# Second layer norm and router of an RWKV + MoE kernel: logits from the uncentred residual, with a router centred on the chip

### What is the reference?

```python
def _layernorm(x, axis=-1, eps=1e-05):
    m = jnp.mean(x, axis=axis, keepdims=True)
    v = jnp.var(x, axis=axis, keepdims=True)
    return (x - m) / jnp.sqrt(v + eps)

x = x + _L0_attn_ref(_layernorm(x), ...)      # time mix: projections, a scan over tokens, output projection
x = x + _L0_ffn_ref(_layernorm(x), router_w, w1, b1, w2, b2, w3, b3)

def _moe_forward(x, router_w, w1, b1, w2, b2, w3, b3):
    xf = x.reshape(-1, H)
    logits = xf @ router_w
    probs = jax.nn.softmax(logits, axis=-1)
    top_p, top_i = jax.lax.top_k(probs, K)
    combine = jnp.sum(jax.nn.one_hot(top_i, E, dtype=probs.dtype) * top_p[..., None], axis=1)
    out = jnp.zeros_like(xf)
    for e in range(E):
        h = jax.nn.silu(xf @ w1[e] + b1[e]) * (xf @ w2[e] + b2[e])
        y = h @ w3[e] + b3[e]
        out = out + combine[:, e, None] * y
    return out.reshape(B, S, H)
```

### What was edited?

The router is centred once on the chip: a matmul with a matrix of 1/128 gives the mean of each router column on every partition, and DVE subtracts it. Logits of the raw residual with the centred router equal the logits of the normalised rows but for the factor rstd of each token, which is positive and so leaves the choice of experts alone. The transposes and logits therefore read the residual itself; the gates' differences are multiplied by rstd ahead of the exponential. The normalised rows that the expert loop gathers are all written by ACT (before, half of them by DVE), at new places in its program. The PSUM banks of transposes and logits change, the Newton steps of the last two chunks move into DVE's routing, and so do the low parts of the down weights of experts 3 and 4.

```diff
...
@@ -226,7 +228,7 @@
 
 
         ps_T, ps_K, ps_V, ps_O, ps_rank, ps_L = psum[0:6]
-        ps_T2 = (ps_rank, ps_T)
+        ps_T2 = (ps_T, ps_K)
         ps_R = psum[6:8]
 
         pe_rows, pe_y = psum[0], psum[7]
@@ -385,6 +387,7 @@
                             pattern=[[0, P]], channel_multiplier=-1).then_inc(pool_step, 1)
             pool.wait_ge(pool_step, 16)
             g.engine_nop().then_inc(consts_ready, 1)
+            g.memset(sel_tmp[:], 1.0 / P).then_inc(mean_ready, 1)
             g.memset(bias[:].bitcast(f32), 0.0).then_inc(pool_step, 1)
             pool.wait_ge(pool_step, 17)
             g.memset(xl[96:P].bitcast(f32), 0.0).then_inc(pool_step, 1)
@@ -538,20 +541,19 @@
             def second_rows(c):
 
                 act.wait_ge(nmr_ready, 4 + c)
+                act.wait_ge(xnT_psum, NC)
                 for t in range(c * CT, (c + 1) * CT):
                     a.activation(xn[:, c, t % CT], xs[:, t], ACT.Identity, bias=nmr[:, NT + t:NT + t + 1],
                                  scale=rstd[:, NT + t:NT + t + 1]).then_inc(xn2_ready[c], 1)
+                act.wait_ge(xn2_ready[c], CT)
+                act.dma_start(xn2_d.rearrange("(n p) c -> p n c", p=P)[:, c * CT:(c + 1) * CT], xn[:, c])\
+                   .then_inc(xn2_out[c], 16)
 
             def second_columns(c):
                 act.wait_ge(xn2T_psum, c + 1)
                 if c >= 2:
                     act.wait_ge(logits_psum, c - 1)
                 a.activation(xn2T[:, c % 2], ps_T2[c % 2][:], ACT.Copy).then_inc(xn2T_ready, 1)
-                act.wait_ge(xn2_ready[c], CT)
-                act.dma_start(xn2_d.rearrange("(n p) c -> p n c", p=P)[:, c * CT:(c + 1) * CT], xn[:, c])\
-                   .then_inc(xn2_out[c], 16)
-
-
 
             inverse_root_guess(0)
             token_rows(0)
@@ -624,24 +626,26 @@
             weights_lo(9)
             normaliser_logarithm(3)
             weights_lo(10)
+            second_columns(0)
             output_scale(3)
+            second_columns(1)
             weights_hi(11)
             second_rows(0)
             weights_lo(11)
             down_weights_hi(4)
+            second_columns(2)
+            inverse_root_guess(5)
+            second_columns(3)
+            inverse_root_guess(6)
             second_rows(1)
-            inverse_root_guess(5)
-            second_columns(0)
-            second_columns(1)
             down_weights_hi(5)
-            inverse_root_guess(6)
-            second_columns(2)
-            second_columns(3)
             weights_hi(12)
             weights_lo(12)
+            second_rows(2)
             down_weights_hi(6)
             weights_hi(13)
-            act.wait_ge(gate_log, 3)
+            second_rows(3)
+            act.wait_ge(gate_log, 4)
             a.activation(pr[:], pr[:], ACT.Exp).then_inc(exp_ready, 1)
             weights_lo(13)
             down_weights_hi(7)
@@ -836,16 +840,6 @@
             def second_statistics(c):
                 dve.wait_ge(x2_ready, c + 1)
                 statistics(3 + c)
-
-            def second_rows(c):
-
-                dve.wait_ge(nmr_ready, 4 + c)
-                dve.wait_ge(xnT_psum, NC)
-                for t in range(c * CT, (c + 1) * CT):
-                    v.tensor_scalar(xn[:, c, t % CT], xs[:, t], rstd[:, NT + t:NT + t + 1],
-                                    nmr[:, NT + t:NT + t + 1], ALU.mult, ALU.add).then_inc(xn2_ready[c], 1)
-
-
 
             dve.wait_ge(x_in[0], 16)
             statistics(0)
@@ -886,6 +880,8 @@
             key_over_maximum(2)
             numerator(1)
             past_denominator(1)
+            dve.wait_ge(router_mean, 1)
+            v.tensor_tensor(centred[:], router[:], ps_O[:, 0:E], ALU.subtract).then_inc(router_centred, 1)
             output(0)
             output_denominator(1)
             current_numerator(1)
@@ -934,12 +930,6 @@
             residual(3)
             second_statistics(3)
             aggregate(6)
-            newton_step(5)
-            second_rows(2)
-            newton_step(6)
-            second_rows(3)
-            down_weights_lo(3)
-            down_weights_lo(4)
 
 
             n = [0]
@@ -980,15 +970,21 @@
 
             FIRST = NT - CT
             dve.wait_ge(logits_psum, NC - 1)
-            top_two(0, FIRST, ps_L)
-            gate_logits(0, FIRST, ps_L)
+            top_two(0, FIRST, ps_V)
+            gate_logits(0, FIRST, ps_V)
+            newton_step(5)
+            newton_step(6)
             dve.wait_ge(logits_psum, NC)
-            top_two(FIRST, NT, ps_V)
+            top_two(FIRST, NT, ps_O)
             v.tensor_tensor(mask[:], oh[:, 0].rearrange("p n e -> p e n"), oh[:, 1].rearrange("p n e -> p e n"),
                             ALU.add).then_inc(mask_ready, 1)
-            gate_logits(FIRST, NT, ps_V)
+            gate_logits(FIRST, NT, ps_O)
             v.tensor_tensor(pr[:, :, E], top[1][:], top[0][:], ALU.subtract).then_inc(gate_log, 1)
-
+            dve.wait_ge(gate_log, 3)
+            v.tensor_tensor(pr[:], pr[:], rstd[:, NT:].unsqueeze(2).broadcast_to([P, NT, 1 + E]), ALU.mult)\
+             .then_inc(gate_log, 1)
+
+            down_weights_lo(3)
             dve.wait_ge(rank_psum, 1)
             flat = "p e n -> p (e n)"
             step(v.tensor_tensor_scan(incl[:].rearrange(flat), keep[:].rearrange(flat), ps_K[:, 0:E * NT],
@@ -1023,6 +1019,7 @@
                                 lo_f[:, part].unsqueeze(2).broadcast_to([P, KN // QUARTERS, P]), ALU.is_equal)\
                  .then_inc(lo_oh_ready, 1)
 
+            down_weights_lo(4)
             down_weights_lo(5)
             dve.wait_ge(idx_psum, 1)
             step(v.tensor_scalar(id_i[:], ps_L[:, 256:256 + NSP], -1.0, None, ALU.add))
@@ -1138,17 +1135,20 @@
             def second_to_channels(c):
                 if c >= 2:
                     pe.wait_ge(xn2T_ready, c - 1)
+                pe.wait_ge(x2_ready, c + 1)
                 for t in range(CT):
-                    pe.wait_ge(xn2_ready[c], t + 1)
-                    last = m.transpose(ps_T2[c % 2][:, t * P:(t + 1) * P], xn[:, c, t], ident[:])
+                    last = m.transpose(ps_T2[c % 2][:, t * P:(t + 1) * P], xs[:, c * CT + t], ident[:])
                 last.then_inc(xn2T_psum, 1)
 
             def router_logits(c):
                 pe.wait_ge(xn2T_ready, c + 1)
-                bank, first = (ps_L, 0) if c < NC - 1 else (ps_V, c * CT)
+                if c == 0:
+                    pe.wait_ge(n2_ready, NC)
+                    pe.wait_ge(router_centred, 1)
+                bank, first = (ps_V, 0) if c < NC - 1 else (ps_O, c * CT)
                 for t in range(CT):
                     n = (c * CT + t - first) * E
-                    last = m.matmul(bank[:, n:n + E], xn2T[:, c % 2, t * P:(t + 1) * P], router[:], start=True, stop=True)
+                    last = m.matmul(bank[:, n:n + E], xn2T[:, c % 2, t * P:(t + 1) * P], centred[:], start=True, stop=True)
                 last.then_inc(logits_psum, 1)
 
             def split_hi(d):
@@ -1182,6 +1182,9 @@
             split_hi(1)
             rows_to_channels(2)
             project(1, RECEPTANCES)
+            pe.wait_ge(router_in, 16)
+            pe.wait_ge(mean_ready, 1)
+            m.matmul(ps_O[:, 0:E], sel_tmp[:], router[:], start=True, stop=True).then_inc(router_mean, 1)
             split_hi(2)
             project(2, KEYS)
             split_lo(1)
@@ -1212,18 +1215,16 @@
             split_lo(9)
             split_hi(11)
             split_lo(10)
+            second_to_channels(0)
+            second_to_channels(1)
             project_output(2)
+            router_logits(0)
+            router_logits(1)
             split_lo(11)
             project_output(3)
-            pe.wait_ge(router_in, 16)
-            pe.wait_ge(wlo_ready, LATE)
-            second_to_channels(0)
-            second_to_channels(1)
-            router_logits(0)
-            router_logits(1)
             second_to_channels(2)
+            router_logits(2)
             second_to_channels(3)
-            router_logits(2)
             router_logits(3)
             split_hi(12)
             split_lo(12)
```

More of the change, by code:

```diff
@@ L96, in rwkv_time_mix_then_routed_moe @@
         router = sb("router", [C, E])
+        centred = sb("centred", [C, E])
         w_two = sb("w_two", [P, E * 2 * WE], f32r)
@@ L125, in rwkv_time_mix_then_routed_moe @@
         ident_ready, consts_ready = sem("ident_ready"), sem("consts_ready")
-        pool_step, pad_id_ready = sem("pool_step"), sem("pad_id_ready")
+        pool_step, pad_id_ready, mean_ready = sem("pool_step"), sem("pad_id_ready"), sem("mean_ready")
+        router_mean, router_centred = sem("router_mean"), sem("router_centred")
         cols_in, proj_in, router_in, bias_in = sem("cols_in"), sem("proj_in"), sem("router_in"), sem("bias_in")
```

### Where does the old version spend its time?

One profiled execution on the slowest core, in us unless ns is written; L12 is line 12 of the kernel. 1 busy time (PEld: TensorE's weight loads), 2 busy tenths in 40 slices (PEclk: granted clock), 3 DMA queues, 4 the chain that ended last, 5 costly groups with the idle time before them and its releaser, 6 DMA issues.

```text
span 234.0 us, 3954 instructions
## 1 busy us (share of the span) xinstructions
PE 202.2 (86%) x1098; PEld 147.4 (63%) x1098; DVE 165.7 (71%) x407; ACT 124.2 (53%) x258; POOL 92.4 (39%) x114
## 2 busy tenths in 40 slices
PE   4899999999789975999999999999999999994000
PEld 1344444443478423488888888888888888884000
DVE  2699999999986799566666666666666666663165
ACT  3669988876852572065555555555555555541053
POOL 7000402002200051756666666666666665334000
PEclk9999999999965697799999999999999999999555
DMA  5921202335436000111111111111111122000495
GB/s 146 309 92 45 57 11 52 127 90 171 143 91 186 0 0 1 45 48 35 48 46 48 46 45 48 45 48 45 45 48 46 48 46 48 22 22 25 125 270 154
DMA packets 18727, 17.35 MB, mean 74 GB/s; under 512 B 3602, under 2 KB 14354, under 8 KB 18708
## 3 DMA queue, kind: packets, MB, share of 16 engines
q1 hardware_dynamic: 14100, 10.94, 16.1%
q0 software_dynamic: 2496, 5.12, 8.2%
q10 hardware_dynamic: 2112, 1.05, 1.5%
HBM read 12.37 MB, written 4.73 MB: 73 GB/s over the span
## 4 chain that ended last, share of the span: by engine, by line
PE 63%; DVE 16%; ACT 10%; DMA 4%; issue 3%; POOL 1%; SPq 1%; POOLq 0%; ACTq 0%; DVEq 0%
PE bank L1300 10%; PE bank L1274 8%; PE bank L1276 8%; PE bank L1275 8%; PE bank L1285 7%; PE bank L1099 5%; PE bank L1301 4%; PE bank L1151 3%; DVE lo_oh L1022 3%; DMA zrow<-expert_rows 2%; PE bank L1264 2%; PE bank L1159 2%; PE bank L1302 2%; ACT xn L542 1%; ACT xn L462 1%
## 5 line engine op out<-in xcount | busy, mean ns | idle before, releaser
L426 POOL DMA_INDIRECT expert_rows<-yrow,sca_i x39 | 38.4, 984 | 35.1 <-DVE yrow L1068 34.8
L1057 DVE TENSOR_TENSOR hid<-silu,bank 128x512 f32<-128x512 f32 x39 | 26.9, 689 | 27.8 <-ACT silu L671 25.8
L417 POOL DMA_INDIRECT rows<-xn_rows,gat_i x39 | 37.9, 972 | 16.6 <-issue 11.0
L1300 PE MATMUL bank<-w_two,hh 128*128 x156 | 41.0, 341 | 1.2 <-DVE yrow L1068 1.2
L1061 DVE TENSOR_TENSOR hl<-bank,hh 128x512 fp32r<-128x512 f32 x39 | 26.9, 691 | 12.3 <-ACT hh L677 12.3
L1301 PE MATMUL bank<-w_two,hl 128*128 x156 | 34.7, 223 | 0.0
L677 ACT ACTIVATE hh<-bank 128x512 fp32r<-128x512 f32 x39 | 23.4, 599 | 21.0 <-PE bank L1285 21.0
L1274 PE MATMUL bank<-w_two,xh 128*128 x78 | 33.8, 434 | 0.0
L671 ACT ACTIVATE silu<-bank 128x512 f32<-128x512 f32 x39 | 23.4, 599 | 17.1 <-PE bank L1276 17.1
L1275 PE MATMUL bank<-w_two,xh 128*128 x78 | 30.7, 393 | 0.0
L1276 PE MATMUL bank<-w_two,xl 128*128 x78 | 30.6, 393 | 0.0
(11 more groups left out here) (155 smaller groups left out, 362.2 us busy)
## 6 DMA issues: line engine op xcount, KB each, us to landing
up_raw<-in_wexp SPq DMA_DIRECT2D x16, 256.0 KB, 2.7
down_raw<-in_wexp SPq DMA_DIRECT2D x8, 256.0 KB, 3.4
zrow<-expert_rows SPq DMA_DIRECT2D x8, 256.0 KB, 5.5
xs<-in_x SPq DMA_DIRECT2D x4, 256.0 KB, 3.2
xn_rows<-xn ACTq DMA_DIRECT2D x4, 256.0 KB, 3.4
out<-xs SPq DMA_DIRECT2D x4, 256.0 KB, 2.5
rows<-xn_rows,gat_i POOLq DMA_INDIRECT x39, 2.6
expert_rows<-yrow,sca_i POOLq DMA_INDIRECT x39, 2.3
```

What stands on the lines that cost most here:

```text
L417: g.indirect_dma_start(out=rows[:, j % AHEAD], out_offset=None, in_=xn2_d, in_offset=bass.IndirectOffsetOnAxis(ap=gat_i[:, j:j + 1], axis=0))\
L426: g.indirect_dma_start(out=z_d, out_offset=bass.IndirectOffsetOnAxis(ap=sca_i[:, j:j + 1], axis=0), in_=yrow[:, j % AHEAD], in_offset=None)\
L1057: v.tensor_tensor(hid[:, j % 2], silu[:, j % 2], pe_h2[j % 2][:], ALU.mult).then_inc(hid_ready, 1)
L1300: m.matmul(pe_y[:, 0:2 * C], hh[:, p, part], w_two[:, bass.ds(at, 2 * C)], start=f == 0, stop=False)
```

### How long did it take before?

| what | value |
|---|---|
| time before, median of 3 runs | 234.19 us (233.21 to 234.46) |
| the profiled execution's own time | 235.75 us |
| its span in the trace | 234.0 us |
| PE busy | 202.2 us (86%) |
| DVE busy | 165.7 us (71%) |
| ACT busy | 124.2 us (53%) |
| POOL busy | 92.4 us (39%) |
| chain that ended last, by engine | PE 63%, DVE 16%, ACT 10%, DMA 4%, issue 3% |

### Faster or slower?

Run time went up by 2.5%.

| | before | after |
|---|---|---|
| median | 234.18 us (233.21 to 234.46) | 240.28 us (238.77 to 241.03) |
| span of the profiled execution | 234.0 us | 239.0 us |
| PE, DVE, ACT, POOL busy | 202.2, 165.7, 124.2, 92.4 us | 196.8, 163.7, 127.1, 92.5 us |

The changed kernel is slower: ratio 1.0252, 95% interval 1.0203 to 1.0301. TensorE is busy for 5.4 us less and VectorE for 2.0 us less; ScalarE is busy for 2.9 us more, which is less than the 6.1 us that the kernel lost. So most of the time must lie in waiting.

What follows compares the result with a forecast made beforehand. Routing was taken to set the end of the stretch before the expert loop, with everything after shifting along. Low part 89.4, load 92.9, splits 97.9, index matmuls 100.8 us: 8.2 us later than 92.6, giving 242.3 us, range 239.3 to 245.0.

Steps and rivals of the forecast that it cites:

- The wait: Ahead of the expert loop: expert 7's load waits for expert 4's low part, ending near 89.4 us; `hi_p` stands behind its high part.
- The gain of earlier routing: Between last residual and expert loop: the one-hot products on VectorE end about 3 us earlier, near 88.8 us.
- The last pair's logits: Router logits on TensorE: they start 3.4 us before 74.6 and were estimated to end 3 to 4 us sooner.
- The product with rstd and one low part: On VectorE ahead of the ranks: added work set against the earlier logits; low parts take 1.29 us for two.
- The load: Transfer of expert 7's down weights after expert 4's low part: takes 3.4 us and lands near 92.9 us.
- From the load to the end of the last split: ScalarE's high part of expert 7, last weight splits and `hi_p`: 5.0 us as before, ending near 97.9 us.
- a lower clock after idling: TensorE, idle during the wait, may add a little at a lower clock; no size given.
- The index matmuls: End of routing: all 64, not the last 16, still to do; four times 0.72 us, to about 100.8 us.
- The sum: End of the index matmuls ahead of the expert loop: about 100.8 us instead of 92.6, 8.2 us later.
- The other side: If expert 7's load and high part do not hold up `hi_p`, 3 us gained stand alone: 231.2 us; faster, chance 0.06.

### Why was the prediction right, and which of its sizes missed?

The forecast was slower, by a wait that the move of two vector operations makes. It gave 242.3 us with a range of 239.3 to 245.0 us; measured were 240.28 us against 234.18 us before. The main cause of the slowdown is the place of the low parts of the down weights of experts 3 and 4 on VectorE: the load of expert 7 waits for expert 4's low part, and ScalarE, whose program has that load's high part ahead of the last weight splits and of `hi_p`, waits for the load. With these two operations put back and all else of the change kept, the kernel took 230.31 us, ratio 0.9813 (0.9726 to 0.9900) to the kernel before, which took 234.77 us when measured again beside it. With the two moved in the kernel before and nothing else changed, it took 243.18 us, ratio 1.0386 (1.0279 to 1.0492).

- **The wait.** The forecast was that expert 7's load waits for expert 4's low part, that ScalarE waits for the load, and that `hi_p` and the last splits stand behind it. It held link by link: in the changed kernel the low part ends at 87.77 us, the load lands at 90.90 us, and ScalarE, idle for 8.65 us, goes on at 90.92 us. That ScalarE's order is the link which costs was shown by moving only expert 7's high part, behind `hi_p` and the last splits: ScalarE waited for the load until 91.72 us, and the kernel took 231.12 us.
- **The gain of earlier routing was put too low.** Forecast were 3 us at the end of the one-hot products, measured 4.6 us (87.16 against 91.79 us). The last pair's logits were thought to end 3 to 4 us sooner; they end at 68.86 instead of 74.56 us, 5.7 us sooner. What counts is when VectorE can start the choice of experts. Before, it waited for the third chunk's logits until 72.96 us; in the changed kernel it starts at 67.13 us, 5.8 us sooner. Newton steps moved into its routing, for which the forecast had no term, take 1.33 us of that (70.58 to 71.91), and the choice ends, with the mask, at 74.67 instead of 79.17 us, 4.5 us sooner.
- **The product with rstd and one low part, ahead of the ranks,** were counted as a cost. They take 0.9 us and cost nothing: before, VectorE idled for 0.96 us at this place, since the rank matmuls stood on TensorE behind weight splits at a granted clock of 0.50.
- **The clock of the logits** had no term in the forecast. In the kernel before eight tiles of logits took 3.42 us, at 0.50; in the changed kernel four tiles take 1.06 us, at 1.00, and TensorE had been busy without a gap from 58 to 64 us. The 0.50 and the 1.00 are TensorE's two levels, 1.2 and 2.4 GHz. The Trainium skill, page "TensorE: Matmul & The Clock Gate", section "What's actually happening", says that the throttled state is the default and activity releases it. The kernel before agrees in its way back up: busy in all of the time from 70 to 82 us, it was granted 0.50, then 0.67, and 1.00 from 82 to 88 us.
- **How sure the larger gain is.** Not all of the 1.6 us between 4.6 and the forecast's 3 need be the change's: with only the two low parts moved, and the routing code of the kernel before, the one-hot products ended at 89.81 us, 2.0 us sooner than in the kernel before. The medians bear the larger gain out: the kernel with the low parts put back is 4.5 us under the kernel before.
- **The load** was put at 3.4 us and took 3.1.
- **From the load to the end of the last split** the forecast was 5.0 us, from the same run of work before; it took 5.8 us (90.92 to 96.72). The forecast named this, a lower clock after idling, but left it out of its sum. TensorE had stood idle for 7.86 us, its granted clock was 0.50 from 88 to 94 us, and a pair of split matmuls took 1.91 us where it takes 1.02 us at the full clock.
- **The index matmuls** were put at four times 0.72 us, 2.9 us. All 64 took 1.88 us: one starts 0.03 us after another, and the 0.20 us that the last one takes stand there once, not four times.
- **The sum.** Forecast: the index list read 8.2 us later (added to 234.19 us this makes 242.4, where the forecast has 242.3). Measured: 6.0 us later (98.63 against 92.59). Of the 2.2 us between, about 1.6 are the gain put too low, 0.3 the load and 1.0 the index matmuls; the splits took 0.8 back.
- **The other side.** It was said that without the hold-up the kernel would take 231.2 us. With the low parts put back it took 230.31 us, against 234.77 us for the kernel before beside it; the gain that the wait hides is 4.5 us and not 3.

### What carries over to other kernels?

An operation that frees a buffer belongs to the path of the next load into it, however short it is and however little its own engine minds: here two operations of 0.6 us, one of them moved from 70 to 87 us, cost 8.4 us in the kernel before and 10.0 us in the changed kernel. Before moving such an operation, follow the load that it releases to its first reader, and look at what stands behind that reader in its engine's order. If a late load cannot be helped, put its reader behind the work that does not need it.

### What did the runs show of the hardware?

In these traces the clock of a stage went with whether TensorE had idled ahead of it, more than with how busy it was in the stage itself. The changed kernel kept 1.00 from 64 to 76 us while busy for 4.62 and 3.24 of 6 us, having been busy from 58 to 64 us throughout. The kernel before fell to 0.69 and 0.50 while busy for 5.25 and 6.00 of 6 us, having been busy for 4.49 us from 58 to 64, with no wait of more than 1.1 us in a piece. The kernel with the low parts back and the logits late went the same way: 4.69 us busy, then 0.74 and 0.50. After its own gaps the changed kernel fell as well, to 0.59 from 76 to 82 us and to 0.50 from 88 to 94 us. No run changed the gaps alone, so it is not shown that they are the cause.

The level can differ between executions too. With the same code up to this place, the first half of the logits took 3.36 us in one kernel and 1.95 us in another. With only a later operation of ScalarE moved, the changed kernel was granted 0.84 from 70 to 76 us, where it had 1.00 before that move.
